# Another spacing of attention steps and output-projection tiles among the expert units of a transformer layer

## The edit

Two constants of the loop that deals out the work are different. The 48 steps are spread over the first 60% of the 113 units instead of 65%: by the integer formula the last step follows unit 68 instead of unit 74. The output-projection tiles then follow each second unit (units 68, 70, ... 82) instead of each third (75, 78, ... 96), and the layernorm block of half 1 follows unit 83 instead of unit 97. No instruction's shape is different.

```diff
         while ui < nun:
             units[ui]()
             ui += 1
-            tgt = min(nst, (nst * ui * 100) // (nun * 65))
+            tgt = min(nst, (nst * ui * 100) // (nun * 60))
             while st_done < tgt:
                 pull2(1)
                 st_done += 1
             if st_done >= nst and ao_left:
                 _fin2()
-                if ui % 3 == 0:
+                if ui % 2 == 0:
                     attn_out_tile(ao_left.pop(0))
             elif st_done >= nst and not ln2h2_done[0]:
                 emit_ln2h2()
```

## The program it belongs to

```python
mod = (_silu(c) @ wmod).reshape(8, 6, 1, -1)      # sa, ca, ga, sb, cb, gb
h = _layernorm(x) * (1 + ca) + sa
x = x + ga * attention(h, wq, wk_down, wv_down, wk_up, wv_up, wo)   # causal, 8 heads, 2 kv heads
h = _layernorm(x) * (1 + cb) + sb
probs = softmax(h @ W_g); top-2 of 8 experts -> combine
routed = sum_e combine[:, e] * ((silu(h @ W_gate[e]) * (h @ W_up[e])) @ W_down[e])
shared = silu(h @ W_shared_gate) * (h @ W_shared_up) @ W_shared_down
x = x + gb * (shared + routed)
```

## Baseline

| | before |
|---|---|
| time, median of 2 runs | 1940.48 us (1936.74 to 1944.22) |
| time of the profiled execution | 1938.87 us |
| its span, slowest core (core 1) | 1937.3 us |
| spans of the 8 cores | 1923.3 to 1937.3 us |
| TensorE matmul busy | 1288.9 us (67%) |
| VectorE busy | 757.9 us (39%) |
| ScalarE busy | 431.7 us (22%) |
| GpSimd busy | 215.5 us (11%) |
| chain that ended last | PE 57%, DVE 16%, issue 11%, DMA 8%, ACT 7% |

### Profiler output for the unedited kernel

One profiled execution on the slowest core, in us unless ns is written; L12 is line 12 of the kernel. 1 busy time (PEld: TensorE's weight loads), 2 busy tenths in 40 slices (PEclk: granted clock), 3 DMA queues, 4 the chain that ended last, 5 costly groups with the idle time before them and its releaser, 6 DMA issues.

```text
span 1937.3 us, 20471 instructions; the slowest of 8 cores (1923.3 to 1937.3 us)
## 1 busy us (share of the span) xinstructions
PE 1288.9 (67%) x5238; PEld 489.0 (25%) x5238; DVE 757.9 (39%) x1449; ACT 431.7 (22%) x733; POOL 215.5 (11%) x226
## 2 busy tenths in 40 slices
PE   4612362246766331658889889896229999999998
PEld 0111121110211101222333333333113333333333
DVE  0354534552145515343333323443553333333333
ACT  0030101110146142425424344212211000000010
POOL 0002020033446770000000000000000000000000
PEclk8855566558855655667989899898559999999999
DMA  9506130179887772001112011111001111122125
GB/s 287 160 0 207 39 125 1 63 243 329 261 254 231 214 226 88 1 12 43 34 44 66 23 66 44 36 60 58 0 1 65 66 66 66 66 66 66 65 75 187
DMA packets 90437, 193.99 MB, mean 100 GB/s; under 512 B 14184, under 2 KB 14248, under 8 KB 90328
## 3 DMA queue, kind: packets, MB, share of 16 engines
q1 hardware_dynamic: 64848, 130.64, 22.0%
q10 hardware_dynamic: 16648, 33.60, 5.5%
q0 software_dynamic: 8832, 28.45, 3.7%
HBM read 155.92 MB, written 36.70 MB: 99 GB/s over the span
## 4 chain that ended last, share of the span: by engine, by line
PE 57%; DVE 16%; issue 11%; DMA 8%; ACT 7%; DVEq 1%; ACTq 0%; POOL 0%; SPq 0%; POOLq 0%
PE ps L950 13%; PE ps L917 13%; PE ps L932 12%; DMA stage<-wmod 4%; PE ps L1088 4%; PE ps L552 4%; PE ps L453 3%; PE ps L1031 3%; DVE h1b L545 2%; DVE h1b L542 2%; DVE st_sm L505 2%; DMA q_aug<-bbf 2%; PE ps L706 2%; DVE x_res L959 1%; PE ps L607 1%
## 5 line engine op out<-in xcount | busy, mean ns | idle before, releaser
L950 PE MATMUL ps<-down_bf,act_e 128*128 128x512 bf16 x1152 | 295.5, 396 | 46.0 <-DVE act_e L940 15.1
L917 PE MATMUL ps<-hT,gate_bf 128*128 128x512 bf16 x1152 | 280.4, 387 | 14.1 <-ACT silu_s L926 7.2
L932 PE MATMUL ps<-hT,up_bf 128*128 128x512 bf16 x1152 | 274.8, 382 | 0.7 <-DVE r_sc L889 0.5
L940 DVE TENSOR_TENSOR act_e<-ps,silu_s 128x512 bf16<-128x512 f32 x144 | 99.6, 692 | 429.8 <-PE ps L932 357.7
L552 PE MATMUL ps<-ident,h1b 128*128 128x128 f32 x256 | 69.6, 427 | 278.4 <-DVE h1b L545 278.4
L959 DVE SCALAR_TENSOR_TENSOR x_res<-ps,comb,x_res 128x512 f32<-128x512 f32 x256 | 191.9, 750 | 147.9 <-PE ps L950 143.8
L926 ACT ACTIVATE silu_s<-ps 128x512 bf16<-128x512 f32 x144 | 86.0, 597 | 556.3 <-PE ps L917 556.1
L1093 ACT ACTIVATE pT<-ps 128x512 bf16<-128x512 f32 (+3 forms) x320 | 158.8, 531 | 142.4 <-PE ps L1088 130.2
L950 PEld LDWEIGHTS ps<-down_bf,act_e 128*128 128x128 bf16 x1152 | 101.2, 100 | 234.7 <-issue 159.8
L917 PEld LDWEIGHTS ps<-hT,gate_bf 128*128 128x128 bf16 x1152 | 112.5, 99 | 159.4 <-issue 34.6
L932 PEld LDWEIGHTS ps<-hT,up_bf 128*128 128x128 bf16 x1152 | 113.3, 99 | 140.7 <-issue 7.9
(11 more groups left out here) (118 smaller groups left out, 824.7 us busy)
## 6 DMA issues: line engine op xcount, KB each, us to landing
stage<-wmod ACTq DMA_DIRECT2D x96, 256.0 KB, 9.1
gate_bf<-wc_g SPq DMA_DIRECT2D x72, 256.0 KB, 4.8
up_bf<-wc_u SPq DMA_DIRECT2D x72, 256.0 KB, 3.2
down_bf<-wc_d SPq DMA_DIRECT2D x72, 256.0 KB, 3.5
pc_in<-w_gate SPq DMA_DIRECT2D x64, 256.0 KB, 5.1
pc_in<-w_up SPq DMA_DIRECT2D x64, 256.0 KB, 4.4
pc_in<-w_down SPq DMA_DIRECT2D x32, 512.0 KB, 4.1
wc_g<-pc_o POOLq DMA_DIRECT2D x36, 256.0 KB, 5.2
```

Source lines behind the costliest of these rows:

```text
L917: tok = P.op("t", lambda e, buf=buf, hc=hc, qc=qc, dc=dc, psg=psg: e.matmul(psg[:, :], gate_bf[:, buf, dc, 128 * hc:128 * (hc + 1)], hT[:, ...
L932: tok = P.op("t", lambda e, hc=hc, qc=qc, dc=dc, psu=psu: e.matmul(psu[:, :], up_bf[:, dc, 128 * hc:128 * (hc + 1)], hT[:, dc, 512 * qc:51 ...
L940: P.op("v", lambda e, hc=hc, qc=qc, ssl=ssl, psu=psu: e.tensor_tensor(act_e[:, hc, 512 * qc:512 * (qc + 1)], psu[:, :], silu_s[:, ssl, :], ...
L950: tok = P.op("t", lambda e, i=i, dch=dch, hc=hc, psd=psd: e.matmul(psd[:, :], act_e[:, hc, 128 * i:128 * (i + 1)], down_bf[:, hc, 512 * dc ...
```

## Timing with the edit

Run time stayed within half a per cent, up by 0.14%.

The changed kernel takes 1943.98 us (median of 43 runs) against 1941.31 us (median of 42 runs) of the kernel before: the ratio is 1.0014 with a 95% interval of 1.0007 to 1.0021, that is 2.7 us more. Some runs of either kernel in which a die had a lower granted clock are in the medians and not in the ratio.

A forecast was written before the change was run, and what follows sets the result against it. TensorE was taken to bound the units, and the chain through VectorE and ScalarE the layernorm block, moved but not hidden. Three small terms summed to about +1 us, giving 1941.5 us, range 1934 to 1950 us.

The forecast's parts named there:

- That the time would hardly move: Whole kernel: predicted 1941.5 us, range 1934 to 1950 us, with 96% for a change within 2%.
- the sum of +1 us: Whole kernel: the three small terms together, about +1 us, with nothing removed and the same instructions in another order.
- That moving the layernorm block hides nothing and costs nothing: Layernorm block of half 1, unit 97 to unit 83: its 118 us are shifted and none of them hidden.
- The first term: Last attention normalisation: first output tile waits for the last multiply of z_sb, last two steps lack a down unit; +1 to +3 us.
- The faster side: Half-clock stretches after normalisations vanish and fewer exponentials alternate with silu: about 1930 us; 2% for faster by over 2%.
- The second term: Tile per two down units: six VectorE evictions, 4.5 us, stay below TensorE's 4.75 us; 0 to +2 us.
- The third term: Gate-and-up pairs split by a step: 3 of 5 instead of 5 of 5, fewer silu waits; at most -2 us.

## Review

### Why the prediction was right, and where it was not

The main cause of the measured 2.7 us is one attention step that the new spacing puts, as the second in a row, in front of the first down projection, where TensorE runs at the lower of its two clock levels. From the last transpose of the layernorm to the first down unit (the down projection of one 128-token tile) the kernel took 45.2 us before and 48.3 us after. With that one step held back by a unit, this returned to 45.2 us and the time from that transpose to the last matmul fell from 1091.4 to 1088.8 us, against 1088.1 us before the change; so this step accounts for 2.6 of the 3.3 us by which that time grew, with about 1 us of uncertainty in each of the two numbers.

Why the step costs so much there is read from the traces and not isolated by a run. TensorE didn't stand idle for its exponentials: it was busy for 4.80 of the 4.91 us in front of the first down unit, at a granted clock of 0.50. The same matmuls took 2.79 us at that clock and 1.51 us at full clock. Over the stretches from the transpose to expert 6 TensorE spent 80.7 us at the lower clock before, 91.6 us after, and 86.9 us with the step held back. Expert 1, into which two normalisations of attention fall now instead of one, has the largest growth; no run isolated it.

**That the time would hardly move** (1941.5 us, 1 us more, 96% within 2%) was right, and so was the sign: 1943.98 us lies in the range of 1934 to 1950 us, 2.7 us above the kernel before. The reasoning had the right ground: the same instructions in another order, units bound by TensorE, a layernorm block that is not hidden wherever it stands. That the result came so near is in part luck: the sum of +1 us had neither the early step nor what stands behind the block.

**That moving the layernorm block hides nothing and costs nothing** was right for this change, by luck. TensorE is busy 26.6 of 118 us in the block before and 27.2 of 118 us after. But what follows the block matters, which the prediction didn't ask. When down projections follow, their evictions (the VectorE instructions that add the result into x_res and free the bank) queue on VectorE behind the last routers, and three down units take 14.0 us instead of 6.4; when gate blocks follow, the loss is 2.2 us. The change moves the block from one place ahead of down projections to another, so the cost stays: in the kernel before, three down units behind the block took 14.4 us. That the neighbour matters was shown by moving only the block to a boundary between two experts in the changed kernel: the stretch from expert 6 to half 1 fell from 254.7 to 250.2 us, by 4.5 us. It is also why each half of the change alone is faster by its stretches (denser steps alone 2.8 us less, denser tiles alone 4.1 us less; by the timing 0.9988, with an interval that holds 1, and 0.9970) while both together are slower: each alone happens to put the block ahead of gate blocks.

**The first term, +1 to +3 us at the last attention normalisation,** was too high at its place. The first output tile does wait for the last multiply of z_sb, 0.47 us. Against the kernel with the denser steps alone, in which a down unit stands between the normalisation and the first tile, the time of expert 5 grew from 58.6 to 61.2 us with two more tiles in it; less 0.9 us for each of them, 0.8 us is left. The prediction looked for steps with no unit between them only at the end of attention; it says "the last two steps stand with no down unit between". It never evaluated the same integer formula at its start, where it gives two steps ahead of the first down unit instead of one. That is the step of the prediction that failed: its sum of +1 us lacked a term of 3.1 us ahead of the first down unit. That the total of the two was still small hid this.

**The faster side,** about 1930 us if the half-clock stretches behind the normalisations vanished, didn't come: the time at the lower clock grew by 10.9 us instead.

**The second term, 0 to +2 us for VectorE,** was about zero. Down units wait 0.65 us for an eviction once a cycle, but two down units and a tile take 5.13 us, which leaves 0.87 us for the tile at 2.13 us a down unit. Before, three and a tile took 7.33 us, which leaves 0.94 us. In these 5.13 us VectorE is busy for 4.21 us and TensorE for 4.48 us, so that VectorE "comes close but stays below" held.

**The third term, at most -2 us for fewer steps between gate blocks,** came to -0.6 us: the gate matmuls' waits on silu from the first down unit to the layernorm block were 6.7 us before and 6.1 us after. ScalarE loads another function table when it changes between exponential and silu, and each such load takes 1283 ns in the trace. The Trainium skill, page "ScalarE: Activation LUTs", section "What ACT_TABLE_LOAD costs", gives the same 1283 ns for the load itself; from the first down unit to the layernorm block the loads ahead of exponentials fell from 9 to 8.

**What is left.** The first stretch grew by 3.1 us. With about 0.9 us for each of the four tiles that moved ahead of expert 6, the second stretch grew by 0.2 us and the third by 0.7 us beyond the move, and the experts of half 1 became 0.7 us shorter. None of these last three was isolated, and the 0.2 us is a net figure: it holds one attention step less and 8 us more at the lower clock. The time of the experts of half 1 was the same 417.5 us in all kernels with the steps over 60% and 418.2 us in all with 65%, and its cause stays open.

### What to carry to other kernels

When work is dealt out by an integer formula, evaluate it at its first and last units, not only its slope: an item that lands among units without work (here, weight loads) can stand where TensorE is still at its lower clock, and then costs almost twice as much (here 2.79 against 1.51 us). Before a serial block is moved, ask what stands behind it on the engine that ends it; work that doesn't need that engine soon is the better neighbour, and here the choice was worth 4.5 us. Differences of this size are read from stretches between two named instructions, as a mean over the cores, together with the time that each stretch spent at the lower clock. Two edits that each gain can lose together when both shift the same block, so try them one at a time and see where it lands.

### What was not expected of the hardware

TensorE's clock after a wait is a good part of these small sums. In the layernorm block the granted clock is 0.52, close to the lower of its two levels, and the first four down matmuls behind it take 1.86 us, 0.47 us each, against 0.24 us in a plain run (8 in 1.89 us). The Trainium skill, page "TensorE: Matmul & The Clock Gate", section "What's actually happening", states the two levels as 1.2 and 2.4 GHz with the low one after idleness; the trace agrees. In the changed kernel the clock rose during the first down unit, which took 2.73 us behind two steps; behind one step it took 3.60 us, all of it at the lower clock. So on core 1 the early step partly paid for itself.
